# Where the softmax is divided by its sums: in the attention stage, or in the output projection

## The chip, the cores and the metric

The kernel runs on one core of a Trainium2 chip. The metric is the device time of one execution in microseconds (us), the median over the runs shown. Engines are TensorE (PE; its weight loads are PEld), VectorE (DVE), ScalarE (ACT), GpSimd (POOL) and SyncE (SP). Each has its own in-order instruction queue, and they wait for one another through semaphores. Most DMAs are issued by SP, the output stores by ACT.

## What is computed

For four sequences of 2048 tokens with 512 channels, a layer norm feeds a causal attention of 16 heads (head dimension 32) and a gated feed-forward product, and both are added to the input:

```python
xn = _layernorm(x)
scores = where(causal, einsum('bhqd,bhkd->bhqk', q, k), -inf)
attn = softmax(scores / sqrt(32), axis=-1)
ctx = einsum('bhqk,bhkd->bhqd', attn, v)
x + (einsum('bsa,oa->bso', ctx, W_o) + b_o) + ffn(xn)
```

All of it is float32. The kernel reaches this precision by splitting operands into a rounded part and a rest ("hi" and "lo") and adding three products.

## The kernel before

Three stages follow one another, each in its own block of five engine programs, with a join between them. They hand over through DRAM.

`project_and_ffn` (L44) makes q, k and v and the feed-forward part. Nothing in it is touched.

`attention` (L510) treats 16 groups of four heads (sequence times head group). A group has NSTEP = 40 steps: for each of four query blocks of 512 tokens (a *unit*), every key tile of 128 up to the diagonal, so units of 4, 8, 12 and 16 steps. In a step PE makes four transposed score tiles (`scores`, L938), ACT turns them into probabilities (L813), and PE multiplies them with v into `o_ps` (`weigh`, L969), four heads side by side as 32 output rows each. POOL adds the probabilities of two steps (L788), and PE multiplies the pair by a 128 x 32 tile of ones into `s_ps` (`total`, L979). Every one of a head's 32 rows of `s_ps` thus holds the same sums. The row maxima come from a second set of score products made ahead of time: PE makes chunks into three banks `scores` (`entry`, L910), and DVE reduces each (`take`, L849). Which chunks stand in which of the six pieces of a step is computed when the kernel is built, in `share_out` (L539). It walks through the pieces with a cost for each and lets chunks in at a rate; from the first four steps after a unit's first it takes 870 ns of DVE time for an inversion. SP writes the finished maxima from `m_row` into a row of `q_stack` (`store_m`, L698), one DMA for each head, whose source is four rows of 128 values.

What follows a unit is the part that the change touches:

- ACT copies `o_ps` to `o_sb` one step after the unit's last (L829), behind a wait for the product `o_norm` of the unit before the last one; it copies `s_ps` to `s_sb` one step later (L835).
- DVE inverts `s_sb` in place, in four pieces of 128 columns in four successive steps (L890 to L896).
- POOL, six steps after the unit's last, multiplies `o_sb` by `s_sb` into `o_norm` (L795).
- SP stores `o_norm` as 128 rows of the scratch tensor `ctx_t` (`store_o`, L718). In SP's queue this store stands ahead of the next `store_m` and the loads of q for the group after the next.

Of `o_sb`, `s_sb` and `o_norm` there are two each, used in turn by unit. There are 64 units.

`project_out` (L1026) goes through 16 blocks of 512 tokens, four for each sequence. Buffers are double, `s = j % 2`. For a block:

- SP waits until the block two back has its low parts (`clo`), issues four loads `ctx<-ctx_t` (L1074, 128 x 512 each), waits until the *output store* of the block two back has landed (L1077), and loads `res<-part` (L1078, 1 MB). The context loads of the next block stand behind that wait.
- ACT rounds the contexts into `ctx_hi` (`split`, L1098), POOL subtracts to get `ctx_lo` (L1124).
- PE makes 48 products of 128 x 512 (L1159), quarter by quarter of the channels, four tokens' tiles and three products in each quarter.
- DVE adds the sums to `res` (L1142), and ACT issues the store `out<-res` (L1103, 1 MB).

In each of the three large transfers of a block a DRAM row piece of 512 values, 2 KB, is one packet; a block moves 512 packets each of `ctx`, `res` and `out`.

Of the kernel before, what the change touches and what calls it, by code (L numbers as in the profile page):

```python
# [8 lines left out]
ALU = mybir.AluOpType  # L9
# [499 lines left out]

def attention(nc, q_hi, q_lo, k_hi, k_lo, v_all, ctx_t):  # L510

# [27 lines left out]
    def share_out():  # L539

        LATENCY = 250
        pieces = []
        for n in range(NSTEP):
            j = max(j for j in range(NB) if S0[j] <= n)
            r = n - S0[j] - j * TT
            w = BLK - max(r, 0) * P
            qk = (max(w, 2 * P) + (P if r >= 0 else 0)) / 2.4 + 50
            invert = 870 if 1 <= n - S0[j] <= TT else 0  # L550
            pieces += [(qk, invert), (qk, 0), (4 * w / 2.4 + 70, 0), (qk, 0), (qk, 0),
                       (4 * w / 2.4 + 70 if n % 2 else 0, 0)]
        entries = ENTRY[AHEAD:] + ENTRY[:AHEAD]

        def cost(x):
            return 200 if len(x) == 1 else 30 + (BLK if x[3] < x[0] else (x[2] + 1) * P) / 0.96

        def place(rate):
            out, begun, now, dve, spare, freed, neg = [], 0, 0, 0, 0, [0] * NX, 0
            for own, invert in pieces:  # L560
                now += own
                dve = max(dve, now) + invert if invert else dve
                spare += own * rate - invert
# [67 lines left out]
    with ExitStack() as ctx:  # L631
# [11 lines left out]
        s_sb = [sb(f"s_sb{s}", [P, BLK]) for s in range(2)]  # L643
        o_n = [sb(f"o_norm{s}", [P, BLK]) for s in range(2)]
        tri = sb("tri", [P, BLK])
# [15 lines left out]
        m_ld = [sem(f"m_loaded{j}") for j in range(NB)]  # L661
        o_st = [sem(f"o_stored{s}") for s in range(2)]
        cst0 = sem("const_base")
        cst = sem("const_ready")
# [11 lines left out]
        s_cp = sem("s_copied")  # L676
        rc_done = sem("recip_done")
        on_done = sem("o_norm_done")

        with nc.Block() as block:  # L680
# [26 lines left out]
            def _(sp):  # L707
                start_counters(sp, [on_done], o_st)
                for j in range(NB):
# [8 lines left out]
                def store_o(g0, u):  # L718

                    par, j = divmod(u, NB)  # L720
                    sp.wait_ge(on_done, g0 * NB + u + 1 + FIRST)
                    sp.dma_start(ctx_t[bass.ds((g0 + par) * P, P), j * BLK:(j + 1) * BLK], o_n[u % 2][:]
                                 ).then_inc(o_st[u % 2], 16)

                def body(g0, last):
# [28 lines left out]
                for s in range(2):  # L754
                    sp.wait_ge(o_st[s], NG * NB // 2 * 16 + DMA_FIRST)

            @block.gpsimd
            def _(pool):
# [20 lines left out]
                def at(g0, x, last):  # L779
                    over, j, kt, n = step(x)  # L780
                    g = g0 + over
                    if n % 2 == 1 and not (last and over == 2):

                        col = max(kt - j * TT, 0) * P
                        pool.wait_ge(ex_done, (g * NSTEP + n + 1) * HG)
                        pool.wait_ge(pv_done, g * NSTEP + n)
                        even, odd = pr[(x - 1) % NPR], pr[x % NPR]
                        nc.gpsimd.tensor_tensor(even[:, :, col:], even[:, :, col:], odd[:, :, col:], ALU.add)\  # L788
                            .then_inc(pair_done, 1)
                    u = unit_ended(x - 6, last)  # L790
                    if u is not None:
# [3 lines left out]
                        nc.gpsimd.tensor_tensor(o_n[u % 2][:], o_sb[u % 2][:], s_sb[u % 2][:], ALU.mult)\  # L795
                            .then_inc(on_done, 1)

                for x in range(PEEL):
# [8 lines left out]
            def _(act):  # L807
# [8 lines left out]
                def at(g0, x, last):  # L816
# [29 lines left out]
            def _(dve):  # L846
# [39 lines left out]
                def at(g0, x, last, peeled=False):  # L886
                    for piece in entries_of(x, last, peeled):
                        for over, e in piece:
                            take(g0, over, e, first=peeled)
                    for piece in range(TT):  # L890

                        u = unit_ended(x - 2 - piece, last)
                        if u is not None:
# [131 lines left out]

def project_out(nc, ctx_t, w_o, part, out):  # L1026

    NBLK = B * NB
    with ExitStack() as ctx:
# [8 lines left out]
        w_lo = sb("wo_lo", [P, ET, D], F32R)  # L1038
        c_raw = [sb(f"ctx{s}", [P, ET, BLK]) for s in range(2)]
        c_hi = [sb(f"ctx_hi{s}", [P, ET, BLK], F32R) for s in range(2)]  # L1040
        c_lo = [sb(f"ctx_lo{s}", [P, ET, BLK], F32R) for s in range(2)]
# [5 lines left out]
        c_ld = [[sem(f"ctx_loaded{s}{e}") for e in range(ET)] for s in range(2)]  # L1047
        r_ld = [sem(f"res_loaded{s}") for s in range(2)]
        chi = sem("ctx_hi_ready")
        clo = sem("ctx_lo_ready")  # L1050
# [7 lines left out]
        with nc.Block() as block:  # L1058
            @block.sync
            def _(sp):  # L1060
                for counter, of_block in TWO_LATE:
                    sp.sem_inc(counter, 2 * of_block)
                start_counters(sp, [], stored)
                for e in range(ET):
                    sp.dma_start(w_raw[:, e, :], w_o[e * P:(e + 1) * P, :]).then_inc(w_ld[e], 16)
                with sp.Fori(0, B) as i:  # L1066
                    for j in range(NB):
                        s = j % 2
                        n = i * NB + j
                        half = i * (NB // 2) + j // 2  # L1070

                        sp.wait_ge(clo, (n + 1) * ET)
                        for e in range(ET):
                            sp.dma_start(c_raw[s][:, e, :],  # L1074
                                         ctx_t[bass.ds(i * (G * P) + e * P, P), j * BLK:(j + 1) * BLK]
                                         ).then_inc(c_ld[s][e], 16)
                        sp.wait_ge(stored[s], half * 16 + DMA_FIRST)  # L1077
                        sp.dma_start(res[s][:], part[bass.ds(i * T + j * BLK, BLK), :]  # L1078
                                     .rearrange("(t p) d -> p t d", p=P)).then_inc(r_ld[s], 16)
# [4 lines left out]
            def _(act):  # L1084
# [4 lines left out]
                def split(i, j):  # L1089
# [6 lines left out]
                    for e in range(ET):  # L1096
                        act.wait_ge(c_ld[s][e], half * 16 + 16)
                        nc.scalar.activation(c_hi[s][:, e, :], c_raw[s][:, e, :], ACT.Copy).then_inc(chi, 1)  # L1098
# [29 lines left out]
            def _(dve):  # L1128
# [4 lines left out]

                with dve.Fori(0, B) as i:
# [30 lines left out]
def build_program(nc, x, w_t, w_o, b_o, mu_r, mu_k, out):  # L1165
# [5 lines left out]
    part = scratch("part", [B * T, D])  # L1171
    ctx_t = scratch("ctx_t", [B * G * P, T])
    project_and_ffn(nc, x, w_t, b_o, mu_r, mu_k, *split, v_all, part)
    attention(nc, *split, v_all, ctx_t)
    project_out(nc, ctx_t, w_o, part, out)

# [26 lines left out]
```

## Time and profile before

| what | value |
|---|---|
| runs | 3702.20, 3691.57, 3709.40 us; median 3702.2 us |
| profiled execution, span from its first instruction to its last | 3699.1 us |
| attention, first step to its last store | 1184 to 3499 us |
| output projection, SP's first issue to the end | 3501.65 to 3699.1 us |
| PE, DVE, ACT, POOL busy | 97%, 63%, 47%, 43% |

No time of its own is given for the profiled execution beside its span; the span lies 3.1 us below the median of the runs and inside what they spread over. Times inside the profile are counted from the span's start. A matmul's end is modelled, so PE's busy share is how densely work was queued, not how near it is to its peak. PEclk is the clock granted to TensorE as a share of 2.4 GHz.

### The profile page before, as it was taken

What the parts mean: (1) busy time and instruction counts of PE and PEld (TensorE: products, weight loads), DVE (VectorE), ACT (ScalarE), POOL (GpSimd) and SP (SyncE); (2) the same over time, 40 slices, a digit from 0 to 9 for tenths busy, and PEclk for the clock granted to TensorE, in tenths of its full rate; (3) what the DMA queues carried; (4) which work ended last, traced back from release to release, by engine and by line L of the source; (5) the groups of instructions that cost most, each with busy time, mean ns of one, the idle gap of its engine ahead of it and who ended that gap; (6) DMA issues with size and microseconds to landing.
All of it is one profiled execution on the core that took longest, in us unless ns stands there. A gap on an engine that the chain in (4) does not pass through costs nothing. (4 is left out here: it accounts for less than half of the span.)

```text
span 3699.1 us, 68037 instructions
## 1 busy us (share of the span) xinstructions
PE 3594.5 (97%) x19536; PEld 2093.0 (57%) x19536; DVE 2322.7 (63%) x4925; ACT 1751.1 (47%) x3368; POOL 1579.9 (43%) x597
## 2 busy tenths in 40 slices
PE   7999999999997999999999999999999999999799
PEld 6887887887884444444444444444444444444387
DVE  6545545545545777777677677677677777777222
ACT  4333333333331555555555555555555555555521
POOL 1112112112113455555556555555555555555543
PEclk9999999999997999999999999999999999999999
DMA  4442342342344432232231231322322312300177
GB/s 151 119 121 81 118 122 81 117 123 81 116 124 92 103 78 47 50 81 55 50 78 47 62 70 40 77 51 54 79 47 50 79 47 61 78 10 10 49 263 254
DMA packets 219870, 315.89 MB, mean 85 GB/s; under 512 B 17632, under 2 KB 84192, under 8 KB 219488
## 3 DMA queue, kind: packets, MB, share of 16 engines
q1 hardware_dynamic: 211040, 294.46, 30.4%
q10 hardware_dynamic: 8448, 16.78, 1.2%
q8 instruction: 186, 3.05, 0.4%
q14 instruction: 196, 1.61, 0.2%
HBM read 176.43 MB, written 134.22 MB: 84 GB/s over the span
## 5 line engine op out<-in xcount | busy, mean ns | idle before, releaser
L813 ACT ACTIVATE probs<-scores_t 128x512 f32<-128x512 f32 (+3 forms) x2560 | 1225.1, 534 | 1056.0 <-PE scores_t L950 558.0
L788 POOL TENSOR_TENSOR probs<-probs 128x2048 f32<-128x2048 f32 (+1 forms) x320 | 1184.2, 3700 | 1070.2 <-ACT probs L813 1070.2
L869 DVE TENSOR_REDUCE m_part<-scores 128x1 f32<-128x512 f32 x1536 | 1015.4, 684 | 341.1 <-PE scores L934 336.2
L934 PE MATMUL scores<-k_stack,q_stack 96*128 96x512 f32 (+2 forms) x2560 | 986.0, 428 | 25.7 <-DMA v_group<-v_all 19.1
L950 PE MATMUL scores_t<-q_stack,k_stack 97*128 97x512 f32 (+2 forms) x2560 | 878.1, 393 | 25.5 <-issue 17.7
L934 PEld LDWEIGHTS scores<-k_stack,q_stack 96*128 96x128 f32 x2560 | 448.8, 194 | 721.9 <-DVE m_part L869 369.1
L874 DVE CUSTOM_DVE_ANT_0 junk<-scores,tri 128x128 f32<-128x128 f32 (+3 forms) x1024 | 488.3, 486 | 268.0 <-PE scores L934 266.6
L965 PE MATMUL o_ps<-probs,v_group 128*32 128x512 f32 (+3 forms) x5120 | 609.1, 548 | 3.1
L950 PEld LDWEIGHTS scores_t<-q_stack,k_stack 97*128 97x128 f32 x2560 | 492.7, 194 | 180.1 <-ACT probs L813 106.3
L210 POOL TENSOR_TENSOR x_block<-x_block,bias 128x512 f32<-128x512 f32 x68 | 137.3, 2048 | 626.4 <-DVE xn L328 626.4
L965 PE MATMUL s_ps<-probs,ones 128*32 128x512 f32 (+1 forms) x2560 | 313.7, 562 | 0.6 <-POOL probs L788 0.5
L464 PE MATMUL ring<-a_hi,w_hi 128*128 128x512 f32 x768 | 305.3, 398 | 7.8 <-DVE f_out L438 3.3
L464 PE MATMUL ring<-a_lo,w_hi 128*128 128x512 f32 x768 | 304.4, 396 | 0.0
L464 PE MATMUL ring<-a_hi,w_lo 128*128 128x512 f32 x768 | 304.3, 396 | 0.0
L896 DVE RECIPROCAL s_sb<-s_sb 128x128 f32<-128x128 f32 x256 | 240.6, 942 | 49.5 <-ACT s_sb L835 49.5
L956 PE MATMUL scores_t<-tri_b,ident_b 128*128 128x128 bf16 x1024 | 237.6, 232 | 0.0
L264 ACT ACTIVATE st_hi<-ring 128x512 fp32r<-128x512 f32 x128 | 76.2, 599 | 313.9 <-PE ring L464 309.0
L464 PE MATMUL ring<-w_hi,b_hi 128*128 128x512 f32 x512 | 209.1, 408 | 2.1 <-DVE st_lo L355 2.1
L221 POOL TENSOR_TENSOR f_out<-f_out,x_block 128x512 f32<-128x512 f32 x64 | 81.7, 1290 | 294.5 <-DVE f_out L438 294.3
L464 PE MATMUL ring<-w_hi,b_lo 128*128 128x512 f32 x512 | 203.1, 397 | 0.0
L464 PE MATMUL ring<-w_lo,b_hi 128*128 128x512 f32 x512 | 202.8, 396 | 0.0
L965 PEld LDWEIGHTS o_ps<-probs,v_group 128*32 128x32 f32 x5120 | 101.6, 108 | 167.5 <-issue 96.1
(87 smaller groups left out, 3301.6 us busy)
## 6 DMA issues: line engine op xcount, KB each, us to landing
q_stack<-q_hi SPq DMA_DIRECT2D x128, 256.0 KB, 4.4
k_stack<-k_hi SPq DMA_DIRECT2D x128, 256.0 KB, 5.5
x_block<-in_x SPq DMA_DIRECT2D x17, 1024.0 KB, 6.9
q_hi<-st_hi SPq DMA_DIRECT2D x64, 256.0 KB, 2.6
q_lo<-st_lo SPq DMA_DIRECT2D x64, 256.0 KB, 3.1
k_hi<-st_hi SPq DMA_DIRECT2D x64, 256.0 KB, 3.3
k_lo<-st_lo SPq DMA_DIRECT2D x64, 256.0 KB, 4.0
v_all<-v_st SPq DMA_DIRECT2D x64, 256.0 KB, 2.5
```

Source lines behind the costliest of these rows:

```text
L210: nc.gpsimd.tensor_tensor(buf[:, t, :], buf[:, t, :], bias[:], ALU.add).then_inc(res_done, 1)
L221: nc.gpsimd.tensor_tensor(f_out[c % 2][:], f_out[c % 2][:], xb[blk % 2][:, t, :], ALU.add).then_inc(part_done, 1)
L464: last = nc.tensor.matmul(out[:], lhs, rhs, start=(k == 0), stop=(k == len(pairs) - 1))
L788: nc.gpsimd.tensor_tensor(even[:, :, col:], even[:, :, col:], odd[:, :, col:], ALU.add)\
L813: nc.scalar.activation(pr[x % NPR][:, h, col:], sT[bank(x * HG + h, PAIR * HG)][:, col:], ACT.Exp, scale=SCALE).then_inc(ex_done, 1)
L869: nc.vector.tensor_reduce(dst, mx[s][:], AX_X, ALU.max).then_inc(mx_freed, 1)
L874: nc.vector.tensor_tensor_reduce(out=junk[s][:, 0:w], in0=mx[s][:, 0:w], in1=tri[:, BLK - w:BLK], scale=1.0, scalar=MASKED, op0=ALU.add, o ...
L896: nc.vector.reciprocal(sums, sums).then_inc(rc_done, 1)
L934: nc.tensor.matmul(dst[:, 0:w], qs[mpar][0:QK_ROWS, h, q0:q0 + P], ks[mpar][0:QK_ROWS, h, c * BLK:c * BLK + w], start=True, stop=True)\
L950: last = nc.tensor.matmul(dst[:, col:], ks[par][0:QK_ROWS + 1, h, kt * P:(kt + 1) * P], qs[par][0:QK_ROWS + 1, h, j * BLK + col:(j + 1) * ...
L956: last = nc.tensor.matmul(dst[:, d:d + P], ident_b[:], tri_b[:], start=False, stop=True, skip_group_check=True)
L965: last = nc.tensor.matmul(dst[h * HD:(h + 1) * HD, col:], lhs[h], pr[x % NPR][:, h, col:], start=(kt == 0), stop=(kt >= STEPS[j] - (1 if d ...
```

## The change

The attention stage no longer divides. SP stores the raw contexts `o_sb` into `ctx_t` and, for each of the four heads, one row of `s_sb` into a new scratch tensor `sums` (one row of 2048 values for each of the 64 heads). ACT's two copies wait until the stores of two units back have landed. DVE's inversions and POOL's products are gone, and `share_out` no longer sets time aside for them, which lays the chunks out anew.

The output projection loads a sequence's sums as 128 x 256, inverts them there, stores them to a scratch tensor `recips`, and loads for each quarter of a block, beside the contexts, the four heads' rows repeated 32 times each. DVE multiplies the contexts by them before ACT's rounding. The loops of SP and DVE are written out instead of run as loops.

```diff
@@ attention, SP: store_o
-                    sp.wait_ge(on_done, g0 * NB + u + 1 + FIRST)
-                    sp.dma_start(ctx_t[bass.ds((g0 + par) * P, P), j * BLK:(j + 1) * BLK], o_n[u % 2][:]
-                                 ).then_inc(o_st[u % 2], 16)
+                    sp.wait_ge(o_cp, g0 * NB + u + 1)
+                    sp.dma_start(ctx_t[bass.ds((g0 + par) * P, P), j * BLK:(j + 1) * BLK], o_sb[u % 2][:]
                                  ).then_inc(o_st[u % 2], 16)
+                    sp.wait_ge(s_cp, g0 * NB + u + 1)
+                    for h in range(HG):
+                        sp.dma_start(sums[bass.ds((g0 + par) * HG + h, 1), j * BLK:(j + 1) * BLK],
+                                     s_sb[u % 2][h * HD:h * HD + 1, :]).then_inc(s_st[u % 2], 16)
@@ attention, POOL
-                        pool.wait_ge(rc_done, (g0 * NB + u + 1) * TT)
-                        pool.wait_ge(o_st[u % 2], (g0 * NB + u - u % 2) * 8 + DMA_FIRST)
-                        nc.gpsimd.tensor_tensor(o_n[u % 2][:], o_sb[u % 2][:], s_sb[u % 2][:], ALU.mult)
@@ attention, ACT
-                        act.wait_ge(on_done, g0 * NB + max(u - 1, 0) + FIRST)
+                        act.wait_ge(o_st[u % 2], (g0 * NB + u - u % 2) * 8 + DMA_FIRST)
                         act.wait_ge(pv_done, g0 * NSTEP + x)
...
+                        act.wait_ge(s_st[u % 2], (g0 * NB + u - u % 2) * (8 * HG) + DMA_FIRST)
@@ attention, DVE
-                            dve.wait_ge(s_cp, g0 * NB + u + 1)
-                            sums = s_sb[u % 2][:, piece * P:(piece + 1) * P]
-                            nc.vector.reciprocal(sums, sums).then_inc(rc_done, 1)
@@ project_out, SP
+                for b in range(2):
+                    load_sums(b)
                 for e in range(ET):
                     sp.dma_start(w_raw[:, e, :], w_o[e * P:(e + 1) * P, :]).then_inc(w_ld[e], 16)
+                store_recips(0)
...
+                        if j == 0:
+                            sp.wait_ge(inv_st[i % 2], (i // 2 + 1) * 16)
+                            if 1 <= i < B - 1:
+                                load_sums(i + 1)
+                        if j == 1 and i < B - 1:
+                            store_recips(i + 1)
                         sp.wait_ge(clo, (n + 1) * ET)
                         for e in range(ET):
                             sp.dma_start(c_raw[s][:, e, :],
+                                         ctx_t[i * (G * P) + e * P:i * (G * P) + (e + 1) * P, j * BLK:(j + 1) * BLK]
                                          ).then_inc(c_ld[s][e], 16)
+                            sp.dma_start(r_raw[s][:, e, :],
+                                         recips[i * H + e * HG:i * H + (e + 1) * HG, j * BLK:(j + 1) * BLK]
+                                         .unsqueeze(1).to_broadcast([HG, HD, BLK])
+                                         ).then_inc(c_ld[s][e], 16)
@@ project_out, DVE
+                def invert(b):
+                    dve.wait_ge(s_ld[b % 2], (b // 2 + 1) * 16)
+                    nc.vector.reciprocal(s_all[b % 2][:], s_all[b % 2][:]).then_inc(inverted, 1)
+                def weigh(n):
+                    for e in range(ET):
+                        dve.wait_ge(c_ld[s][e], (n // 2 + 1) * 32)
+                        nc.vector.tensor_tensor(c_raw[s][:, e, :], c_raw[s][:, e, :], r_raw[s][:, e, :], ALU.mult)\
+                            .then_inc(weighed, 1)
+                invert(0)
+                weigh(0)
...
+                        if j == 0 and i < B - 1:
+                            invert(i + 1)
+                        if n < NBLK - 1:
+                            weigh(n + 1)
```

## Rows read from the trace of the kernel before

**Rows 1.** The page: span, and busy time of each engine.

```profile
span 3699.1 us, 68037 instructions
PE 3594.5 (97%) x19536; PEld 2093.0 (57%) x19536; DVE 2322.7 (63%) x4925; ACT 1751.1 (47%) x3368; POOL 1579.9 (43%) x597
```

**Rows 2.** Windows: stretch, length, then busy per engine, PEclk, DMA share, GB/s.

```profile
1240.00:3480.00 2240.00, 2213.76 (x13518) 1010.16 (x13516) 1611.38 (x3792) 1266.83 (x2630) 1238.96 (x376) 0.99 0.24 55
3511.00:3694.00 183.00, 178.86 (x768) 146.68 (x768) 42.99 (x64) 38.08 (x62) 79.49 (x63) 0.98 0.75 262
3520.00:3590.00 70.00, 70.00 (x311) 57.95 (x310) 18.55 (x28) 13.77 (x23) 28.21 (x23) 1.00 0.71 246
3667.00:3674.00 7.00, 4.51 (x14) 3.27 (x13) 2.48 (x4) 3.03 (x5) 4.98 (x4) 0.76 1.05 393
3505.00:3510.00 5.00, 0.00 (x0) 0.00 (x0) 2.62 (x4) 2.64 (x6) 0.40 (x1) 0.50 0.91 285
```

**Rows 3.** Waits of the whole span: total us, times, longest.

```profile
PEld scores L934 <- DVE m_part L869: 369.1, 518, 1.5
PEld scores L934 <- DVE m_part L874: 133.2, 215, 1.8
```

**Rows 4.** Groups of instructions, shapes apart: count, busy us, mean ns, idle before.

```profile
L934 PE MATMUL scores<-k_stack,q_stack 96*128 96x512 f32 x1761 | 750.4, 447 | 4.3 <-issue 2.3 <-DVE m_part L869 1.4
L896 DVE RECIPROCAL s_sb<-s_sb 128x128 f32<-128x128 f32 x256 | 240.6, 942 | 49.5 <-ACT s_sb L835 49.5
L795 POOL TENSOR_TENSOR o_norm<-o_sb,s_sb 128x512 f32<-128x512 f32 x64 | 81.7, 1276 | 4.9 <-DVE s_sb L896 4.9
...
L1159 PE MATMUL out_ps<-wo_hi,ctx_hi 128*128 128x512 f32 x256 | 101.7, 397 | 21.6 <-POOL ctx_lo L1124 21.6
```

**Rows 5.** Timeline of SP late in one unit: start, length, issues.

```profile
2238.15 0.38 SPq L722 DMA_DIRECT2D ctx_t<-o_norm  x1
2238.68 2.46 SPq L703 DMA_DIRECT2D q_stack<-m_row  x4
```

**Rows 6.** Timeline from the attention's end to the projection's first product.

```profile
3493.13 0.60 ACT L835 ACTIVATE s_sb<-s_ps 128x512 f32<-128x512 f32 x1 [0.48 <-PE s_ps L965]
3493.76 3.39 DVE L896 RECIPROCAL s_sb<-s_sb 128x128 f32<-128x128 f32 x4 [39.24 <-ACT s_sb L835]
3498.51 0.33 SPq L722 DMA_DIRECT2D ctx_t<-o_norm  x1
3501.65 1.85 SPq L1065 DMA_DIRECT2D wo_raw<-in_w  x4
3503.90 1.97 SPq L1074 DMA_DIRECT2D ctx<-ctx_t  x4
3507.69 1.29 DVE L1131 TENSOR_TENSOR wo_lo<-wo_raw,wo_hi 128x512 fp32r<-128x512 f32 x2 [1.25 <-ACT wo_hi L1087]
3508.90 0.63 ACT L1098 ACTIVATE ctx_hi<-ctx 128x512 fp32r<-128x512 f32 x1 [0.65 <-DMA ctx<-ctx_t]
3510.92 0.80 PE L1159 MATMUL out_ps<-wo_hi,ctx_hi 128*128 128x512 f32 x1 [17.86 <-POOL ctx_lo L1124]
```

**Rows 7.** Waits of SP, 3511 to 3699 us, and landings of the projection's transfers.

```profile
SPq L1078 <- DMA out<-res: 115.3, 14, 13.0
...
ctx<-ctx_t SPq DMA_DIRECT2D x64, 256.0 KB, 7.4
res<-part SPq DMA_DIRECT2D x16, 1024.0 KB, 6.4
out<-res ACTq DMA_DIRECT2D x16, 1024.0 KB, 8.2
```

**Rows 8.** DMA view, 3340 to 3348 us: packets by size, and its only issues.

```profile
DMA packets 34, 0.03 MB, mean 4 GB/s; under 512 B 16, under 2 KB 32, under 8 KB 32
...
q_stack<-m_row SPq DMA_DIRECT2D x4, 2.0 KB
```

**Rows 9.** DMA view, 3388 to 3398 us: a context store and four such rows.

```profile
DMA packets 176, 0.27 MB, mean 27 GB/s; under 512 B 32, under 2 KB 48, under 8 KB 176
```

More of the change, by code:

```diff
@@ L507, in _, with attention @@
                                 transposes(n + 1, range(2, ET))
-def attention(nc, q_hi, q_lo, k_hi, k_lo, v_all, ctx_t):
+def attention(nc, q_hi, q_lo, k_hi, k_lo, v_all, ctx_t, sums):
     NG = B * G
@@ L549, in share_out @@
             qk = (max(w, 2 * P) + (P if r >= 0 else 0)) / 2.4 + 50
-            invert = 870 if 1 <= n - S0[j] <= TT else 0
-            pieces += [(qk, invert), (qk, 0), (4 * w / 2.4 + 70, 0), (qk, 0), (qk, 0),
-                       (4 * w / 2.4 + 70 if n % 2 else 0, 0)]
+            pieces += [qk, qk, 4 * w / 2.4 + 70, qk, qk, 4 * w / 2.4 + 70 if n % 2 else 0]
         entries = ENTRY[AHEAD:] + ENTRY[:AHEAD]
@@ L559, in place @@
             out, begun, now, dve, spare, freed, neg = [], 0, 0, 0, 0, [0] * NX, 0
-            for own, invert in pieces:
+            for own in pieces:
                 now += own
-                dve = max(dve, now) + invert if invert else dve
-                spare += own * rate - invert
+                spare += own * rate
                 first = begun
@@ L643, in attention @@
         s_sb = [sb(f"s_sb{s}", [P, BLK]) for s in range(2)]
-        o_n = [sb(f"o_norm{s}", [P, BLK]) for s in range(2)]
         tri = sb("tri", [P, BLK])
@@ L662, in attention @@
         o_st = [sem(f"o_stored{s}") for s in range(2)]
+        s_st = [sem(f"s_stored{s}") for s in range(2)]
         cst0 = sem("const_base")
@@ L676, in attention @@
         s_cp = sem("s_copied")
-        rc_done = sem("recip_done")
-        on_done = sem("o_norm_done")
         with nc.Block() as block:
@@ L707, in _ @@
             def _(sp):
-                start_counters(sp, [on_done], o_st)
+                start_counters(sp, [], o_st + s_st)
                 for j in range(NB):
@@ L755, in _ @@
                     sp.wait_ge(o_st[s], NG * NB // 2 * 16 + DMA_FIRST)
+                    sp.wait_ge(s_st[s], NG * NB // 2 * HG * 16 + DMA_FIRST)
             @block.gpsimd
@@ L789, in at @@
                             .then_inc(pair_done, 1)
-                    u = unit_ended(x - 6, last)
-                    if u is not None:
-                        pool.wait_ge(rc_done, (g0 * NB + u + 1) * TT)
-                        pool.wait_ge(o_st[u % 2], (g0 * NB + u - u % 2) * 8 + DMA_FIRST)
-                        nc.gpsimd.tensor_tensor(o_n[u % 2][:], o_sb[u % 2][:], s_sb[u % 2][:], ALU.mult)\
-                            .then_inc(on_done, 1)
                 for x in range(PEEL):
@@ L889, in at @@
                             take(g0, over, e, first=peeled)
-                    for piece in range(TT):
-                        u = unit_ended(x - 2 - piece, last)
-                        if u is not None:
-                            dve.wait_ge(s_cp, g0 * NB + u + 1)
-                            sums = s_sb[u % 2][:, piece * P:(piece + 1) * P]
-                            nc.vector.reciprocal(sums, sums).then_inc(rc_done, 1)
                 for x in range(PEEL):
@@ L1023, in _, with project_out @@
                     at(NPAIRS - 1, NG - 2, x, True)
-def project_out(nc, ctx_t, w_o, part, out):
+def project_out(nc, ctx_t, sums, recips, w_o, part, out):
     NBLK = B * NB
@@ L1039, in project_out @@
         c_raw = [sb(f"ctx{s}", [P, ET, BLK]) for s in range(2)]
+        r_raw = [sb(f"recip{s}", [P, ET, BLK]) for s in range(2)]
+        s_all = [sb(f"sums{s}", [P, H * T // P]) for s in range(2)]
         c_hi = [sb(f"ctx_hi{s}", [P, ET, BLK], F32R) for s in range(2)]
@@ L1048, in project_out @@
         r_ld = [sem(f"res_loaded{s}") for s in range(2)]
+        s_ld = [sem(f"sums_loaded{s}") for s in range(2)]
+        inverted = sem("sums_inverted")
+        inv_st = [sem(f"recips_stored{s}") for s in range(2)]
+        weighed = sem("ctx_weighed")
         chi = sem("ctx_hi_ready")
@@ L1063, in _, with load_sums, store_recips @@
                 start_counters(sp, [], stored)
+                def load_sums(b):
+                    sp.dma_start(s_all[b % 2][:], sums[b * H:(b + 1) * H, :].rearrange("h (c t) -> (h c) t", c=P // H)
+                                 ).then_inc(s_ld[b % 2], 16)
+                def store_recips(b):
+                    sp.wait_ge(inverted, b + 1)
+                    sp.dma_start(recips[b * H:(b + 1) * H, :].rearrange("h (c t) -> (h c) t", c=P // H), s_all[b % 2][:]
+                                 ).then_inc(inv_st[b % 2], 16)
+                for b in range(2):
+                    load_sums(b)
                 for e in range(ET):
                     sp.dma_start(w_raw[:, e, :], w_o[e * P:(e + 1) * P, :]).then_inc(w_ld[e], 16)
-                with sp.Fori(0, B) as i:
+                store_recips(0)
+                for i in range(B):
                     for j in range(NB):
@@ L1074, in _ @@
                             sp.dma_start(c_raw[s][:, e, :],
-                                         ctx_t[bass.ds(i * (G * P) + e * P, P), j * BLK:(j + 1) * BLK]
+                                         ctx_t[i * (G * P) + e * P:i * (G * P) + (e + 1) * P, j * BLK:(j + 1) * BLK]
[3 more added lines that the diff above has]
+                                         .unsqueeze(1).to_broadcast([HG, HD, BLK])
                                          ).then_inc(c_ld[s][e], 16)
                         sp.wait_ge(stored[s], half * 16 + DMA_FIRST)
-                        sp.dma_start(res[s][:], part[bass.ds(i * T + j * BLK, BLK), :]
+                        sp.dma_start(res[s][:], part[i * T + j * BLK:i * T + (j + 1) * BLK, :]
                                      .rearrange("(t p) d -> p t d", p=P)).then_inc(r_ld[s], 16)
@@ L1096, in split @@
                     for e in range(ET):
-                        act.wait_ge(c_ld[s][e], half * 16 + 16)
+                        act.wait_ge(weighed, n * ET + e + 1)
                         nc.scalar.activation(c_hi[s][:, e, :], c_raw[s][:, e, :], ACT.Copy).then_inc(chi, 1)
@@ L1132, in _ @@
                                             ALU.subtract).then_inc(wlo, 1)
-                with dve.Fori(0, B) as i:
+                def invert(b):
+                    dve.wait_ge(s_ld[b % 2], (b // 2 + 1) * 16)
+                    nc.vector.reciprocal(s_all[b % 2][:], s_all[b % 2][:]).then_inc(inverted, 1)
+                def weigh(n):
+                    s = n % 2
+                    for e in range(ET):
[4 more added lines that the diff above has]
+                weigh(0)
+                for i in range(B):
                     for j in range(NB):
@@ L1172, in build_program @@
     ctx_t = scratch("ctx_t", [B * G * P, T])
+    sums, recips = (scratch(n, [B * H, T]) for n in ("sums", "recips"))
     project_and_ffn(nc, x, w_t, b_o, mu_r, mu_k, *split, v_all, part)
-    attention(nc, *split, v_all, ctx_t)
-    project_out(nc, ctx_t, w_o, part, out)
+    attention(nc, *split, v_all, ctx_t, sums)
+    project_out(nc, ctx_t, sums, recips, w_o, part, out)
 def kernel(**inputs):
```

## The prediction

> **What bounds the kernel now.** I read the page first [rows 1]: PE is busy 97% of 3699.1 us and DVE 63%. Such a share is an average, so I asked for windows by stage [rows 2]. In the attention's steady stretch (2240 us) PE is busy for 2213.8 us, idle for 26.2; DVE is busy for 1611, 72%. The order of PE's work is the limit there. The waits [rows 3] look worse: PE's weight loads stood 502.3 us for DVE to empty a score bank (369.1 + 133.2). But a weight load may wait while an earlier matmul runs, and the 26.2 us say that nearly all of it did.
>
> The projection is different. PE is busy for 178.9 of 183 us, and at the full clock a block of 48 products takes 70 / 311 x 48 = 10.8 us [rows 2]. But the DMA engines are busy 75% of the stage at 262 GB/s, and SP stood 115.3 us for output stores to land [rows 7]. That wait holds back the next loads. This stage has about a quarter of its transfer time to spare, and no more.
>
> **The DMA engines' price.** A block moves 3 x 512 packets of 2 KB. Share and rate give a packet's time on one of 16 engines: 1.05 x 16 x 2048 B / 393 GB/s = 88 ns when everything is queued, 94 ns over the stage, 105 ns in the worst window (0.91, 285 GB/s) [rows 2]. Today an engine has 96 packets in a block: 96 x 94 ns = 9.0 us, under PE's 10.8.
>
> **On how many engines a transfer runs** can be counted. In a window whose only program DMAs are four `m_row` stores there are 16 packets under 512 B, and 16 of 512 B [rows 8]. The first are the semaphore writes: 4 for each store. A window with one more DMA, the store of a 128-row tile, has 32 of them, so this one wrote 16 [rows 9]. A store of `m_row` has a source of 4 rows, `o_norm` one of 128. I read this as one semaphore write for each engine that takes part: a transfer whose outer dimension is 4 runs on four engines. The new loads of `recips` have just this form: `[HG, HD, BLK]` is 4 x 32 x 512, 4 outermost. Four of them in each block would each put 128 packets on four engines. Nothing but the address differs between them, so I take the same four each time. Those engines then have 96 + 4 x 32 = 224 packets in a block: 224 x 88 ns = 19.7 us, against 10.8 on PE.
>
> The Trainium skill states the rule outright ("DMA: Bandwidth & Descriptors", section "Why a DMA increments its semaphore by 16 and not by 1"): a DMA runs on the largest k up to 16 that divides the slowest dimension of both sides, on the lowest-numbered engines, and the same page's "Rules for kernel authors" warns of a small outer dimension with a broadcast. By that rule k is 4 and the sum is the one below; without it, it would be that of rival A. The counts above agree with the number of engines; no row shows which ones they are.
>
> **The sum, part by part.**
>
> *Attention, removed.* DVE loses 256 inversions, 240.6 us; POOL 64 products, 81.7 us [rows 4]. Neither sets the pace. From above, PE can win at most the part of the 502.3 us that goes with DVE's work removed: DVE's 1611 us in the window make 1665 over the stage's 2315 us, 240.6 / 1665 is 14.5%, and that of 502.3 is 73 us. Chunks of 512 columns last 447 ns here and 397 in the projection [rows 4], so some stretching is real. From below: the new layout of chunks can lose as well, and I allow 15 us. The nearest row is PE's idle time, 26.2 us, part of it DVE's and part ACT's; I take a gain of 15.
>
> *Attention, added.* SP issues four more DMAs for each unit, at the pitch of the `m_row` stores 2.46 / 4 = 0.6 us [rows 5]: 2.5 us a unit, ahead of the next `store_m`. But SP's wait moves from six steps after the unit to two. A step is 2315 / 640 = 3.6 us, so that is some 14 us earlier, and both leave earlier than now. ACT's new waits are for stores of two units back; a unit is 36 us on average, and even the crowded stores of 1 MB land in 8.2 [rows 7]. Nothing; if that cover were gone, PE would wait for a row of maxima. The four 2 KB rows are nothing to DMA engines used 24% [rows 2].
>
> *End of the attention.* Now: sums copied at 3493.7, inverted until 3497.2, multiplied, stored from 3498.5 [rows 6]. After: four short stores from 3493.8, the last at 3495.6. Gain 3.5 us, with the landing.
>
> *Start of the projection*, in us from SP's first issue (3501.65). Now contexts are issued at 2.3 and PE starts at 9.3 [rows 6]. After: two loads of sums push the weights back by 1.1, so `w_lo` ends at 7.3 + 1.1 = 8.4. Then DVE inverts 128 x 256 (2 x 942 ns, to 10.3), SP stores it (3.1 to the next issue, as the last store of the attention took [rows 6]), and the contexts are issued at 13.4. On four engines the first pair is 8 + 32 packets, 3.5 us, and I allow 2 to land: 18.9; product 0.7, rounding and rest 2.0 as now: PE starts at 21.6.
>
> *Projection, steady.* 16 blocks x 224 packets x 88 ns = 315 us on the four loaded engines. Block 1's loads wait for the second inversion, behind the products of block 0: 5 us of idleness. The later inversions wait for additions of the block before, and the engines have a block's backlog then. The dependency loop (store landed 8 to 10 us, loads of four pairs 18, last quarter and additions 7) is some 35 us for three blocks, against 3 x 19.7 of engine work, so the engines set the pace. DVE's 64 products and POOL's work are hidden in that. Tail behind the last row: product, rounding and rest 2.7, the last 12 products at the lower clock 12 x 0.45 = 5.4, addition and store 5: 13 us.
>
> Stage: 13.4 + 315 + 5 + 13 = 346 us, against 3699.1 - 3501.65 = 197.4: +149. All: +149 - 3.5 - 15 = +130. Against the profiled execution that is a span of 3829; the run's median lies 3 above the span, so I predict 3832 us.
>
> *Its bounds.* No row lies under 88 ns, so below it I allow as much as it lies under 94: at 82 ns the packets take 21 us away. At 105 ns they add 61. The attention can bring 58 more, or 30 less. PE idle for 9 us in each block falls to 1.2 GHz, as it did after a 2.9 us gap in the window at 3667 us (granted 0.76 on average [rows 2]). A block wholly at 1.2 GHz takes 21.6 us, 2 more than the engines: up to +30 us. Together, not all at once: 3765 to 3915.
>
> **The rivals.**
>
> A. *The loads spread over all 16 engines*, or over a different four each time. For it: the semaphore counts are from a transfer between SBUF tensors. Against it: the outer dimension is 4 all the same. Then each engine has 128 packets: 128 x 94 ns = 12.0 us, with the longer loop 12.6, against 10.8 for the 12 or so blocks in which the lead is used up: +20 us. Start 21.6 - 9.3 = +12.3, end -3.5, attention -15: 3702 + 14 = 3716 us.
>
> B. *Faster: the chunks are what PE waits for.* The mechanism: DVE frees the banks sooner in every unit's second to fifth step, and weight loads come in time. Its price is 73 us at most, and it decides only where the projection costs less than that, so if the loads spread as in A: 3702 + 29 - 73 = 3658 us. Against it: 26 us of idle PE. With four engines it can't win, since 73 is less than 149.
>
> C. *Four engines, and the queue order makes it worse.* SP's loads stand behind the landing of a store, which must pass the same four engines. If the store waits for all that is queued ahead of it, instead of taking turns, 5 us of each block are idle: +80, 3912 us. Against it: two blocks' buffers keep work queued.
>
> **How the numbers follow.** Four engines at their own pace: 0.84. C: 0.06. A: 0.07. B: 0.03. The predicted time is that of the first. The range 3765 to 3915 holds nine tenths of the first case and half of C, 0.79, and A and B lie outside. A measurement can tell 0.5%, 18.5 us. Faster by more is B: 0.03. Within it lies most of A: 0.06. Slower: 0.91.
>
> **What would show it.** Right: in the projection PE is idle near half of each block, ACT's or DVE's waits are for `recip` loads, mean DMA share is far under 0.75 while packets are more, and the DMA view of a window with `recip` loads has 4 semaphore packets for each. PE's clock falls in every block. The attention is shorter by 5 to 30 us, its inversions gone, and PE's busy time about the same. Wrong: a DMA share near 1 and blocks of 12 to 13 us (A), an attention shorter by over 50 us (B), idle stretches on all DMA engines between a store's issue and its landing (C).

## The result, and the profile after

The changed kernel takes 3857.9 us (3856.7 to 3861.2, four runs) against 3703.7 us before: a ratio of 1.0429, 95% interval 1.0408 to 1.0451. The prediction was 3832 us, slower, with a range of 3765 to 3915.

The page of the changed kernel, beside [rows 1]:

```profile
span 3859.5 us, 68130 instructions
PE 3647.2 (95%) x19536; PEld 2115.2 (55%) x19536; DVE 2183.7 (57%) x4737; ACT 1740.4 (45%) x3368; POOL 1499.9 (39%) x533
```

DVE lost its inversions, POOL its products, and neither made anything shorter. Where the time came is seen by stage. The windows of the changed kernel, beside [rows 2] (the columns are those of [rows 2]): the attention's steady stretch, the whole projection, 80 us in its middle, and 5 us of a kind that recurs, 4 to 6 us long, about every 20 us:

```profile
1240.00:3490.00 2250.00, 2223.77 (x13540) 1017.64 (x13537) 1434.55 (x3549) 1256.30 (x2632) 1160.35 (x314) 0.99 0.24 55
3512.00:3859.50 347.50, 216.45 (x768) 158.49 (x768) 92.23 (x136) 42.88 (x68) 81.26 (x64) 0.85 0.64 199
3600.00:3680.00 80.00, 52.19 (x179) 38.83 (x180) 21.62 (x32) 9.46 (x15) 18.99 (x16) 0.83 0.65 203
3740.00:3745.00 5.00, 4.29 (x12) 3.31 (x13) 0.69 (x1) 0.63 (x1) 1.94 (x2) 0.66 0.26 102
```

In the attention DVE's share fell from 72% to 64%, and PE is busy for 2223.8 of 2250 us, idle for 26 us as before. The projection went from 197.4 to 347.5 us, +150.1. The last row is the whole story in one line: for 5 us on end the DMA engines are 26% busy and move 102 GB/s. A share of 0.26 is the time of 4.2 engines, and 102 GB/s is four times 25.5 GB/s, a little more than the 23.4 GB/s of an engine where all sixteen are busy (393 / 16.8, [rows 2]). I read it as four engines busy and twelve idle; the view gives a mean of the sixteen, and the packet counts below give the four. Over the whole projection the mean share is 0.64, *less* than the 0.75 of [rows 2], while more is moved: 199 GB/s over 347.5 us are 69 MB, against 51 MB before. A mean share of 0.64 looks like room, and there was none.

Who waits, in the projection (3500 to 3860 us; total us, times, longest):

```profile
ACT ctx_hi L1115 <- DVE ctx L1159: 290.2, 64, 13.7
...
DVE ctx L1159 <- DMA recip<-recips: 244.7, 64, 9.5
PEld out_ps L1193 <- POOL ctx_lo L1141: 152.6, 56, 25.4
```

It is one chain: the repeated rows arrive late, then the product, the rounding, the rest and PE. DVE's queue shows the period of a block. Starts of a block's four additions in the timeline:

```profile
3603.38 2.48 DVE L1176 TENSOR_TENSOR res<-out_ps,res 128x512 f32<-128x512 f32 x4
3623.00 2.48 DVE L1176 TENSOR_TENSOR res<-out_ps,res 128x512 f32<-128x512 f32 x4
3648.29 2.48 DVE L1176 TENSOR_TENSOR res<-out_ps,res 128x512 f32<-128x512 f32 x4
3668.13 2.48 DVE L1176 TENSOR_TENSOR res<-out_ps,res 128x512 f32<-128x512 f32 x4
3687.53 2.48 DVE L1176 TENSOR_TENSOR res<-out_ps,res 128x512 f32<-128x512 f32 x4
```

A block takes 19.4 to 19.8 us, against 10.8 on PE alone. One of them takes 25.3. SP's waits (same stretch) say why: four times it stood for an inversion, up to 12.4 us. The first of the four is at the stage's start, the other three where the next sequence's sums are inverted; these are the joins of the sequences.

```profile
SPq L1095 <- DMA out<-res: 91.0, 12, 9.0
SPq L1064 <- DVE sums L1153: 41.8, 4, 12.4
```

The joint of the two stages, beside [rows 6]:

```profile
3508.50 0.60 ACT L828 ACTIVATE s_sb<-s_ps 128x512 f32<-128x512 f32 x1 [0.48 <-PE s_ps L951]
3509.12 1.11 SPq L721 DMA_DIRECT2D sums<-s_sb  x4
3511.96 0.84 SPq L1058 DMA_DIRECT2D sums<-sums  x2
...
3519.60 1.74 DVE L1153 RECIPROCAL sums<-sums 128x256 f32<-128x256 f32 x1
3521.37 0.33 SPq L1064 DMA_DIRECT2D recips<-sums  x1
3523.08 0.33 SPq L1087 DMA_DIRECT2D ctx<-ctx_t  x1
...
3533.33 0.80 PE L1193 MATMUL out_ps<-wo_hi,ctx_hi 128*128 128x512 f32 x1 [24.89 <-POOL ctx_lo L1141]
```

From the last copy of sums to SP's first issue of the projection it is 3.5 us now and was 8.5, a gain of 5.1. PE starts 21.4 us into the projection instead of 9.3, a loss of 12.1.

### The profile page after: what moved, and what is told of

It is laid out like the page before. It is cut to its first block and busy times, and to the rows that moved or that the text cites. A ratio compares the mean times of both kernels' runs of the same rounds, so it can differ in the third digit from the quotient of the medians.

```text
span 3859.5 us, 68130 instructions
## 1 busy us (share of the span) xinstructions
PE 3647.2 (95%) x19536; PEld 2115.2 (55%) x19536; DVE 2183.7 (57%) x4737; ACT 1740.4 (45%) x3368; POOL 1499.9 (39%) x533
## 2 busy tenths in 40 slices
DMA packets 229983, 334.25 MB, mean 87 GB/s; under 512 B 18272, under 2 KB 85856, under 8 KB 229600
## 5 line engine op out<-in xcount | busy, mean ns | idle before, releaser
L862 DVE TENSOR_REDUCE m_part<-scores 128x1 f32<-128x512 f32 x1536 | 1031.8, 688 | 451.0 <-PE scores L920 437.2
L920 PE MATMUL scores<-k_stack,q_stack 96*128 96x512 f32 (+2 forms) x2560 | 1000.0, 431 | 25.3 <-DMA v_group<-v_all 19.0
L920 PEld LDWEIGHTS scores<-k_stack,q_stack 96*128 96x128 f32 x2560 | 460.3, 196 | 714.8 <-DVE m_part L862 408.8
L1193 PE MATMUL out_ps<-wo_hi,ctx_hi 128*128 128x512 f32 x256 | 117.3, 458 | 129.1 <-POOL ctx_lo L1141 128.9
```

The costliest lines, as they stand in the source:

```text
L862: nc.vector.tensor_reduce(dst, mx[s][:], AX_X, ALU.max).then_inc(mx_freed, 1)
L920: nc.tensor.matmul(dst[:, 0:w], qs[mpar][0:QK_ROWS, h, q0:q0 + P], ks[mpar][0:QK_ROWS, h, c * BLK:c * BLK + w], start=True, stop=True)\
L1193: last = nc.tensor.matmul(ps[s * TT + t][:], cx[:, e, t * P:(t + 1) * P], wx[:, e, :], start=(e + k == 0), stop=(e == ET - 1 and k == 2))
```

## The experiments

**How many engines: 16, 8, 4 and 2 rows outermost.** The theory is that a load with 4 rows outermost runs on four engines, the same four each time. The rivals: SP's queue with its waits (S), and a DRAM row that is slow to read again and again (V). Three kernels change the form of the load; the packets stay 128 for a quarter. In `rows16` the inverted sums are stored four times (in `rows8` twice), so that each copy is repeated less, 8 times (16 times) in place of 32:

```diff
-                                         recips[i * H + e * HG:i * H + (e + 1) * HG, j * BLK:(j + 1) * BLK]
-                                         .unsqueeze(1).to_broadcast([HG, HD, BLK])
+                                         recips[i * H + e * HG:i * H + (e + 1) * HG, :, j * BLK:(j + 1) * BLK]
+                                         .rearrange("h k t -> (h k) t")
+                                         .unsqueeze(1).to_broadcast([HG * 4, HD // 4, BLK])
```

`rows2` splits each load in two; every row is still repeated 32 times:

```diff
+                            for h in range(0, HG, 2):
+                                sp.dma_start(r_raw[s][h * HD:(h + 2) * HD, e, :],
+                                             recips[i * H + e * HG + h:i * H + e * HG + h + 2, j * BLK:(j + 1) * BLK]
+                                             .unsqueeze(1).to_broadcast([2, HD, BLK])
```

> The changed kernel, but the inverted sums are stored four times each, so that the load of a quarter has 16 rows outermost, each repeated 8 times, in place of 4 rows repeated 32 times: the same 128 packets of 2 KB. Theory (a load with 4 rows outermost runs on the same four DMA engines, whose 224 packets a block take 20.9 us): now 128 packets on every engine, 12.0 us at 94 ns, 12.6 with the dependency loop, so 16 x (20.9 - 12.6) = 133 us less, 3725 us. Rival S (SP's queue: the loads wait behind the landing of a store and behind an inversion): nothing changes, 3850 to 3870 us. Rival V (reading one DRAM row over and over is slow on any engine): no better than 3830 us.

> As rows16, but with two copies: 8 rows outermost, each repeated 16 times. Theory of the engines: the eight loaded ones have 96 + 64 = 160 packets a block, 14.9 to 15.0 us, so 16 x 5.9 = 95 us less than the changed kernel, 3763 us. Rivals S and V: 3850 to 3870 us. If the engines changed from load to load, this would be as fast as rows16.

> The changed kernel, but each quarter's load is two loads of 2 rows, each repeated 32 times: the same packets again, four more issues a block. Theory of the engines: the two loaded ones have 96 + 256 = 352 packets a block, 32.8 us at 93 ns: 16 x 11.9 = 190 us more, 4048 us. Rivals S and V: 3858 to 3875 us, some 0.5 us of issuing for each further DMA that isn't hidden.

Measured: 3776.0, 3796.3 and 4010.4 us. The order is the one that the number of engines gives, over a range of 234 us, with the same packets in the loads. `rows2` also settles rival V: it reads the same rows as the changed kernel, as often each, and takes 152 us more, where V and S allowed at most 3875 us. The number of engines is seen in the packets under 512 B of the whole run. Changed kernel, `rows8`, `rows16`, and `no_recip_load`, a kernel of the next experiment that leaves out the 64 loads:

```profile
DMA packets 229983, 334.25 MB, mean 87 GB/s; under 512 B 18272, under 2 KB 85856, under 8 KB 229600
```

```profile
DMA packets 230815, 334.78 MB, mean 88 GB/s; under 512 B 18592, under 2 KB 86688, under 8 KB 230432
```

```profile
DMA packets 232479, 335.83 MB, mean 89 GB/s; under 512 B 19232, under 2 KB 88352, under 8 KB 232096
```

```profile
DMA packets 221535, 317.47 MB, mean 85 GB/s; under 512 B 18016, under 2 KB 85600, under 8 KB 221152
```

Without the 64 loads there are 256 fewer, 4 for each load. `rows8` has 320 more: 64 loads x 4 further engines, and 4 further stores x 16. `rows16` has 960 more: 64 x 12 and 12 x 16. `rows2` has 18272, as the changed kernel: 128 loads x 2. `rows2` takes 29.5 us a block. With 352 packets on the loaded engines, and these busy throughout, that is 84 ns each:

```profile
3607.32 2.48 DVE L1177 TENSOR_TENSOR res<-out_ps,res 128x512 f32<-128x512 f32 x4
3636.96 2.48 DVE L1177 TENSOR_TENSOR res<-out_ps,res 128x512 f32<-128x512 f32 x4
3666.45 2.48 DVE L1177 TENSOR_TENSOR res<-out_ps,res 128x512 f32<-128x512 f32 x4
```

The changed kernel's 19.4 are 224 packets of 87 ns. From 224 to 352 packets a block grew by 10.1 us, 79 ns for each further packet, and in the stretch at 102 GB/s a packet on one of four engines takes 4 x 2048 B / 102 GB/s = 80 ns. I had expected 93 ns, from the changed kernel's mean block with the 25 us ones in it, hence 4048 instead of 4010. But `rows16` missed by 51 us and `rows8` by 33: with the engines relieved something else came up. In the profile of `rows16` the additions start 15.5 us apart on average instead of 12.6; two blocks, at the joins, take 22.0, and the last ones 14.4 to 15.4. More of that below.

**No repeated loads at all.** `no_recip_load` drops the load and sets the factor to ones once; the contexts aren't divided by their sums.

> The changed kernel without the repeated loads: the factor is set to ones once, so the contexts aren't divided by their sums. The sums are still loaded, inverted and stored, and the products made. Theory of the engines: 96 packets a block, PE sets the pace again at 10.8 to 11.4 us a block; start 12 us late as in the changed kernel: 3700 to 3712 us. Rival S: over 3800 us, as its waits all stay.

Measured 3716.9 us, ratio 1.0039 (1.0021 to 1.0057). SP still waits four times for an inversion (27.3 us in all, 41.8 in the changed kernel), and 141 of the 154 us are gone. Rival S, as the main cause, falls.

**The loads alone, in the kernel before.** Nothing else of the change, and nobody waits for them but SP, two blocks later:

```diff
+                        sp.wait_ge(rep_ld[s], half * (16 * ET) + DMA_FIRST)
...
+                            sp.dma_start(r_raw[s][:, e, :],
+                                         ctx_t[bass.ds(i * (G * P) + e * P, 4), j * BLK:(j + 1) * BLK]
+                                         .unsqueeze(1).to_broadcast([4, P // 4, BLK])
+                                         ).then_inc(rep_ld[s], 16)
```

In `before_plus_rows16` the 4 is 16 each time.

> The kernel before, with one thing added: for each quarter of a block SP also loads 4 rows of the contexts, each repeated 32 times, into a buffer that nobody reads; SP waits for those of two blocks back. Theory of the engines: 224 packets a block on four engines, 20.9 us: 16 x (20.9 - 11.3) = 154 us more than before, 3857 us. Rival S or a chain through inversion and product: no such chain here, so at most 3730 us.

> As before_plus_rows4, but 16 rows outermost, each repeated 8 times. Theory of the engines: 128 packets on every engine, 12.0 to 12.6 us a block: 15 to 25 us more than before, 3718 to 3728 us. Rival V: about as slow as before_plus_rows4.

Measured: 3833.6 us, ratio 1.0347 (1.0327 to 1.0367), with 19.7 us a block; and 3728.6 us, ratio 1.0065 (1.0046 to 1.0085). The same bytes, once on four engines and once on sixteen: 132 and 27 us. Here nothing that computes waits for the loads, so the price is that of the engines, without the chain through product and rounding. (This pair also changes how often a row is repeated, 32 times and 8; `rows2` above is the run that parts the two.) The same window of both (3600 to 3680 us), four rows and then sixteen:

```profile
3600.00:3680.00 80.00, 56.12 (x196) 41.54 (x196) 9.93 (x16) 10.10 (x16) 20.38 (x16) 0.86 0.67 212
```

```profile
3600.00:3680.00 80.00, 70.07 (x282) 55.59 (x281) 15.64 (x24) 15.16 (x24) 30.82 (x24) 0.94 0.98 325
```

The second is what a stage bound by all its DMA engines looks like: a share of 0.98, and 0.98 x 16 x 2048 B / 325 GB/s = 99 ns a packet, 128 of them 12.6 us; its blocks took 13.2 on average.

**The attention alone.** `new_attention_alone` puts the changed attention before the old projection: contexts go out undivided. `new_attention_old_layout` also keeps the old `share_out`, with its time for inversions.

> The changed attention with the projection of before: the contexts go out undivided, the sums are stored and not used. The prediction's own value: 15 us in the steady part and 3.5 at the end, 3685 us. The order of PE's work as the limit: 3.5 us at the end and nothing else, 3700 us. If the +8 us that the changed kernel's first group of heads lost belong to the new layout of chunks: 3708 us. DVE as PE's brake (rival B): 3630 us.

> As new_attention_alone, but the chunks lie as in the kernel before (time for inversions still set aside when they are laid out). If the layout costs nothing, equal to new_attention_alone within 5 us; if the layout cost the first group's 8 us, 8 us faster than it.

Measured: 3703.7 us, ratio 1.0000 (0.9989 to 1.0011), and 3695.9 us, ratio 0.9975 (0.9963 to 0.9987). Taking 241 us of work from DVE and 82 from POOL brought 6 us by the medians and 5 to 14 by the interval, of which 5.1 lie at the end. The new layout took them back: 7.7 us by the medians. The waits of PE's weight loads, new layout and then old:

```profile
PEld scores L920 <- DVE m_part L862: 413.0, 549, 1.5
PEld scores L920 <- DVE m_part L867: 213.2, 294, 1.9
```

```profile
PEld scores L923 <- DVE m_part L865: 417.9, 570, 1.5
PEld scores L923 <- DVE m_part L870: 133.0, 213, 1.8
```

The wait [rows 3] on which I had based both the 15 us and rival B did not shrink when DVE's load did: 502 us before, 551 with the inversions gone. So the inversions were not what made it; that it is the time a bank takes round, from PE to DVE and back, is my reading. With the new layout it is 626 us. But in the two profiled executions PE's busy time in the steady stretch is within 1.1 us, and the attention with the new layout even ended 2.3 us earlier, so the traces don't show where the layout's 7.7 us lie.

**The wait at a sequence's join.** SP stores the next sequence's inverted sums in the last block instead of the second:

```diff
-                        if j == 1 and i < B - 1:
+                        if j == 3 and i < B - 1:
                             store_recips(i + 1)
```

> The changed kernel, but SP stores the inverted sums of the next sequence ahead of the last block's loads instead of the second block's. In the changed kernel the additions of successive blocks end 19.4 us apart, but 25.3 apart twice, where SP stood for an inversion. If that wait is the cause, 2 x 6 = 12 us less: 3846 us. If the engines had a backlog over it, as the prediction said, nothing changes: 3858 us.

Measured 3834.3 us, 24 less than the changed kernel (28 less when each is held against the kernel before that ran beside it, 3707.7 and 3703.7 us). In the profiles the projection is 332.1 us instead of 347.5, so 15.5 of them are this; there are three joins, and I had counted two. The rest lies ahead of the projection, which the edit doesn't touch: in the profiled executions the stage starts 10.2 us earlier. The last section tells of this. SP's wait for inversions fell to 6.8 us, once (the first):

```profile
SPq L1064 <- DVE sums L1153: 6.8, 1, 6.8
```

**What holds `rows16` at 15.5 us a block.** In its trace the additions of a block stand in DVE's queue behind the next block's products, and so behind that block's loads:

```profile
3729.99 0.80 DVE L1161 TENSOR_TENSOR ctx<-ctx,recip 128x512 f32<-128x512 f32 x1 [1.77 <-DMA recip<-recips]
3732.15 1.22 DVE L1161 TENSOR_TENSOR ctx<-ctx,recip 128x512 f32<-128x512 f32 x1 [1.36 <-DMA recip<-recips]
3733.29 2.47 DVE L1178 TENSOR_TENSOR res<-out_ps,res 128x512 f32<-128x512 f32 x4
```

The store waits for the additions, SP's loads for the store. I moved the products to POOL, in the changed kernel and in `rows16` (the core of the edit):

```diff
+                                pool.wait_ge(c_ld[s][e], half * 32 + 32)
+                                nc.gpsimd.tensor_tensor(c_raw[s][:, e, :], c_raw[s][:, e, :], r_raw[s][:, e, :],
+                                                        ALU.mult).then_inc(weighed, 1)
...
-                        if n < NBLK - 1:
-                            weigh(n + 1)
```

> The changed kernel with the products of contexts and inverted sums made by POOL, so that DVE's additions of a block no longer stand behind the next block's loads in DVE's queue. Theory of the engines: their 224 packets stay, 18.8 to 19.7 us a block, 3845 to 3860 us. Rival D (the loop of two blocks through DVE's queue, store landing 9.4 + loads 26 + additions 3 = 38.9 us, sets the pace by itself): with that loop stretched over three blocks, 13 to 15 us a block and at most 3790 us.

> rows16 with the products made by POOL. rows16 took 15.3 us a block, not the 12.6 expected; in its trace the additions of a block start 1.1 us after the next block's last product, and the store's landing (11) + loads (14.5) + product and additions (4) come to 30 us for two blocks. If DVE's order is that cause: 13.1 us a block as in before_plus_rows16, 14 x 2.2 = 31 us less than rows16, 3745 us. If it isn't: 3776 us.

Measured: 3845.5 and 3774.7 us. The first is as the engines' theory has it, with 19.7 us a block; that it is 12 us less than the changed kernel fits the joins, as SP waits for an inversion only once now, 6.7 us at the start. The second is hardly faster than `rows16` (3776.0): in the profiles the projection takes 267.5 us instead of 273.7, where 31 less were expected. So DVE's queue by itself is not the brake. Its trace shows that the hold moved. ACT, then DVE, in `rows16_pool`:

```profile
3692.59 0.63 ACT L1117 ACTIVATE ctx_hi<-ctx 128x512 fp32r<-128x512 f32 x1 [1.83 <-POOL ctx L1145]
3695.07 0.63 ACT L1117 ACTIVATE ctx_hi<-ctx 128x512 fp32r<-128x512 f32 x1 [1.84 <-POOL ctx L1145]
3695.31 0.38 ACTq L1122 DMA_DIRECT2D out<-res  x1
```

```profile
3685.22 2.66 DVE L1175 TENSOR_TENSOR res<-out_ps,res 128x512 f32<-128x512 f32 x4 [8.22 <-PE out_ps L1192]
```

The additions were done at 3687.9, and the store is issued at 3695.3: in ACT's queue it stands behind the next block's four roundings (`split(n + 1)`, then `store(n)`), which wait for the products, which wait for the loads. That the order of ACT's queue holds it is what the trace shows; a kernel with the store ahead of the roundings wasn't tried, so it isn't shown that 13.2 us would follow, and what holds `rows16` stays in part open.

**Mended as far as it went.** `all_mended` is `rows16_pool` with the late store, and with the first inversion ahead of the weights' rests on DVE.

> rows16_pool with the late store of the inverted sums, and with the first sequence's sums inverted ahead of the weights' rests. By the parts: 2 x 7 us at the sequences' joins and up to 7 at the start less than rows16_pool, 3724 us, with 20 us of it left over the kernel before: the repeated loads' 128 packets on every engine and what is left of the later start.

Measured 3770.6 us, ratio 1.0177 (1.0152 to 1.0203): 4 us of the 21 that were expected over `rows16_pool`. Fourteen of the 21 were to come from the joins, and that wait was not there any more. SP's waits for inversions in `rows16_pool`:

```profile
SPq L1065 <- DVE sums L1162: 6.8, 1, 6.8
```

It is the one at the start. Some blocks are long all the same, 20 to 25 us: the additions of blocks 5 and 9 (from 0) in `rows16_pool`, and of blocks 3, 7 and 11 in `all_mended`. Each is a block ahead of whose loads SP issues the four stores of inverted sums, 2.9 us of issuing; with the stores moved, the long blocks moved too and didn't go. That these stores are the cause was not tested. The 4 us are at the start: the first additions come 30.0 us into the projection instead of 34.5. None of the forms that still divide came closer to the kernel before than these 3770.6 us.

## Why the prediction was right, and where it was off

- *What bounds the kernel*: right. PE's order in the attention; in the projection, a quarter of the transfer time to spare.
- *Four engines, read from the semaphore packets*: right. The loads had 4 such packets each, by the counts above, and the number of engines spans 234 us. By the Trainium skill ("DMA: Bandwidth & Descriptors", "Why a DMA increments its semaphore by 16 and not by 1") the number is the largest one up to 16 that divides the slowest dimension of both sides, dimensions of size 1 left out. The counts agree for 2, 4, 8 and 16 rows. That the same four serve every load I had assumed; a rotation would have left 128 packets on an engine and at most the time of `rows16`.
- *224 packets x 88 ns = 19.7 us a block*: measured 19.4, or 87 ns. That one price fits is in part luck: it lies between the 80 ns of the stretch at 102 GB/s and the 99 ns of sixteen loaded engines. Of the signs that were named, PE was idle for 35% of the time in the middle of the stage (27.8 of 80 us), not near half, and the mean DMA share was 0.64, less far under 0.75 than the words say.
- *Projection 346 us*: measured 347.5, but terms cancel. Ahead of the first context load it took 11.1 us (13.4 predicted), the engines 16 x 19.4 = 310 (315), and from the last block's last product on DVE to the end 11.3 (13). What remains, 15 us, is idleness between blocks, which I had put at 5, since "the engines have a block's backlog" at the later joins. That was wrong, and `late_store` won 15.5 us in this stage.
- *Start +12.3*: measured +12.1, but again two misses cancel: the contexts were issued at 11.1 us instead of 13.4, and the first pair took 7.4 us to arrive instead of 5.5. *End -3.5*: -5.1.
- *Attention, a gain of 15*: this is the step that failed. With the 3.5 us at the end the attention was to bring 18.5 us; by itself it is worth 0 (-4 to +4), so this is most of the 26 us by which the prediction was short. I took part of PE's 26 us of idle time to be DVE's doing; it stayed at 26 us with DVE 72% or 64% busy. And I had weighed the new layout only as a bound: it costs 7.7 us.
- *The rivals*: A, with spread loads, was put at 3716 us and `rows16`, which spreads them, took 3776: I had a loop of three blocks through SP's wait, and did not see that in DVE's and ACT's queues a block's last step stands behind the next block's loads. B is out: removing DVE's inversions brought 14 us at most, not 73. C is out: it needed 5 us of idleness in each block beside the packets' 19.7, and a block took 19.4, with the products in DVE's queue, and 19.7 without.

The rest of the difference is not settled part by part. The profiled execution spent 10.3 us more ahead of the projection than the one before; the last section shows that two executions of the same attention can differ by as much.

## What to carry to other kernels

Before a load is made cheap by repeating rows, look at the outer dimension of its source and destination: with 2, 4, 8 and 16 rows there it decided how many DMA engines carried the load, and the kernel took 4010, 3858, 3796 and 3776 us. Four packets under 512 B for a transfer instead of sixteen in the DMA view give it away, and so does a stretch at a flat 102 GB/s. Give the transfer 16 rows outermost, if need be by storing copies. A low mean DMA share doesn't say that DMA isn't the limit.

Work taken from an engine that another one seems to wait for is worth at most what the waiting engine is really idle: here 26 us, and hardly any of it came back. Look also for a queue in which a block's last step stands behind steps that wait for the next block's loads: moving the products away from DVE's queue left the same hold in ACT's. What taking it away altogether would bring wasn't measured.

## What the runs showed of the hardware

The granted clock at the start of the attention differs between executions, and with it the time. The same stretch, 1190 to 1240 us, of the kernel before and of `before_plus_rows4`, which have the same attention, then of the changed kernel and of `late_store`, which have the same attention too:

```profile
1190.00:1240.00 50.00, 47.98 (x223) 23.18 (x222) 42.35 (x97) 18.49 (x38) 13.89 (x4) 0.85 0.79 158
```

```profile
1190.00:1240.00 50.00, 48.37 (x184) 24.19 (x183) 37.41 (x87) 15.31 (x31) 9.60 (x4) 0.63 0.73 148
```

```profile
1190.00:1240.00 50.00, 49.26 (x176) 25.30 (x179) 37.67 (x89) 14.25 (x29) 9.29 (x3) 0.58 0.76 145
```

```profile
1190.00:1240.00 50.00, 47.78 (x209) 21.94 (x207) 40.29 (x96) 16.66 (x34) 12.77 (x4) 0.84 0.80 152
```

A granted 0.58 or 0.63 instead of 0.84 or 0.85 means that PE stayed longer at 1.2 GHz, though it was busy over 95% of the 50 us in all four. The first group of heads ended 6.5 us later in `before_plus_rows4` than in the kernel before, and 6.6 us later in the changed kernel than in `late_store`. That is not all of it: by the attention's end the two pairs were 13.0 and 10.2 us apart, and where those further microseconds come from is not shown. The runs of the kernel before lie in two clusters, near 3700 and near 3709 us; that this clock parts them is likely by its size and not shown, as these runs have no profile. Either way it is as much as most effects one would look for in this attention, so the stages are better compared one by one.

A product of two 128 x 512 tiles on DVE took 0.69 us in the changed kernel every time, and up to 1.74 in `rows16`. One of 1.22 us is shown above; it began while POOL was at a subtraction. What slows it wasn't tested by itself.
